# First expert unit: its own table and an earlier gather; one region clear moved to the second body

## The diff under test

The table of the units begun early is filled in two parts. The first part, for unit 0 alone (`EARLY = 1`), is filled at position 14 of the last body but one, from the counts of batches 0 to 4. The second, for units 1 to 4, is filled at position 10 of the last body from the counts of six batches; it has four operations more, which take off what unit 0 took. The rows of unit 0 are gathered at position 8 of the last body, ahead of the scattering of batch 5, and wait in addition for half of the last body's scores and for the cleared regions. The last eighth of the regions is cleared at position 2 of the second body, and no longer at position 9 of the last one.

```diff
+EARLY = 1
...
+LATE_LAST_AT = {**LATE_AT, 14: ['begin']}
-LAST_AT = {..., 8: ['gather_logits', 'soft', 'top'],
+LAST_AT = {..., 8: ['gather_first', 'gather_logits', 'soft', 'top'],
            9: ['prefix'], 10: ['begin']}
...
-    body(B - 2, 0, pre=True, post=True, late=LATE_AT)
+    body(B - 2, 0, pre=True, post=True, late=LATE_LAST_AT)
...
-                if pos == 9:
+                if pos == 9 and not (isinstance(b, int) and b == B - 1):
                     clear(b)
+                if pos == 2 and isinstance(b, int) and b == 1:
+                    clear(B - 1)
...
             def begin(b, par):
-                if isinstance(b, int) and b == B - 3:
-                    fill_begun(nc, dve, table_links, begun_ready, COUNT, const, QR[:, :, :].rearrange("p k n -> p (k n)"), TAKEN, tables)
+                first, units = (0, EARLY) if b == B - 4 else (EARLY, BEGUN - EARLY)
+                fill_begun(nc, dve, table_links, begun_ready, COUNT, const, (QR if first == 0 else SQ)[:, :, :].rearrange("p k n -> p (k n)"), TAKEN, tables, first, units)
...
     link(v.reduce_sum(full, over, AX.X))
+    if again:
+        step = take(NE)
+        link(v.tensor_tensor(full, full, TAKEN[:, :], ALU.subtract))
+        link(v.tensor_copy(step, full))
+        link(v.tensor_tensor(step[:, 0:NE - 1], TAKEN[:, 1:NE], TAKEN[:, 0:NE - 1], ALU.subtract))
+        link(v.tensor_tensor(step, full, step, ALU.subtract))
...
         for t in range(NUNITS):
+            if t == EARLY:
+                sp.wait_ge(begun["begun_ready"], 2)
...
             if t == 0:
                 sp.wait_ge(begun["s_full"], UNITS * B)
-                sp.wait_ge(begun["rows_clear"], 16 * B)
+                sp.wait_ge(begun["rows_clear"], 16 * (B - 1))
+                sp.wait_ge(begun["last_clear"], 16)
...
             if t == 0:
                 pool.wait_ge(begun["begun_ready"], 1)
                 pool.wait_ge(begun["pre_full"], PRE_USES * B)
+                pool.wait_ge(begun["rows_clear"], 16 * (B - 1))
+                pool.wait_ge(begun["last_clear"], 16)
+                pool.wait_ge(begun["s_full"], UNITS * B - UNITS // 2)
...
-            if t == 1:
-                pool.wait_ge(begun["rows_clear"], 16 * B)
+            if t == EARLY:
+                pool.wait_ge(begun["begun_ready"], 2)
...
-        def begin(b, par):
-            if isinstance(b, int) and b == B - 3:
-                gather_rows(0)
-        do["begin"] = begin
+        def gather_first(b, par):
+            gather_rows(0)
+        do["gather_first"] = gather_first
```

More of the change, by code:

```diff
@@ L77 @@
            11: ['top'], 13: ['prefix']}
-LAST_AT = {0: ['chan'], 1: ['chan_add'], 2: ['chan_stats'], 3: ['chan_norm'], 6: ['z3t0', 'z3t1'], 7: ['logits'], 8: ['gather_logits', 'soft', 'top'],
+LATE_LAST_AT = {**LATE_AT, 14: ['begin']}
+LAST_AT = {0: ['chan'], 1: ['chan_add'], 2: ['chan_stats'], 3: ['chan_norm'], 6: ['z3t0', 'z3t1'], 7: ['logits'], 8: ['gather_first', 'gather_logits', 'soft', 'top'],
            9: ['prefix'], 10: ['begin']}
-STEPS = [name for at in (FIRST_AT, EARLY_AT, PRE_AT, POST_AT, LAST_AT) for names in at.values() for name in names] + ['tables']
+STEPS = [name for at in (FIRST_AT, EARLY_AT, PRE_AT, POST_AT, LAST_AT) for names in at.values() for name in names] + ['tables', 'gather_first']
 TAIL_AT = {0: [('chan', B - 2)], 2: [('chan_add', B - 2), ('residual', B - 1)], 3: [('untok0', B - 1)], 5: [('untok1', B - 1), ('residual_rows', B - 1)],
@@ L304, in program @@
         table_links = sem("table_links")
-        rows_clear, x1_ready, x1_links, choices_clear = sem("rows_clear"), sem("x1_ready"), sem("x1_links"), sem("choices_clear")
+        rows_clear, last_clear, x1_ready, x1_links, choices_clear = sem("rows_clear"), sem("last_clear"), sem("x1_ready"), sem("x1_links"), sem("choices_clear")
         x_kept = sem("x_kept")
@@ L407, in clear @@
                              .rearrange("a p e f -> (a p) e f"),
-                             ZERO[:, :].unsqueeze(1).to_broadcast([P, NE, C * ROW])).then_inc(rows_clear, 16)
+                             ZERO[:, :].unsqueeze(1).to_broadcast([P, NE, C * ROW])).then_inc(last_clear if isinstance(b, int) and b == B - 1 else rows_clear, 16)
             def att(b, par, pos, first):
@@ L473, in prefix @@
             def prefix(b, par):
-                pool.wait_ge(rows_clear, 16 * (b + 1))
+                if isinstance(b, int) and b == B - 1:
+                    pool.wait_ge(last_clear, 16)
+                else:
+                    pool.wait_ge(rows_clear, 16 * (b + 1))
                 wait_alone(pool, slot_ready, b + 1, alone)
@@ L1186, in program @@
         begun = dict(begun_ready=begun_ready, rows_known=rows_known, pre_full=pre_full, pre_free=pre_free, q_stored=q_stored, n_stored=n_stored, s_full=s_full,
-                     rows_clear=rows_clear, choices_clear=choices_clear, x1_added=x1_added, x_kept=x_kept, pv_done=pv_done, po_read=po_read, late_free=late_free)
+                     rows_clear=rows_clear, last_clear=last_clear, choices_clear=choices_clear, x1_added=x1_added, x_kept=x_kept, pv_done=pv_done, po_read=po_read, late_free=late_free)
         apart = ExitStack()
@@ L1254, in subtile_of, with fill_begun @@
     return first_block(t) // HALVES
-LINKS_BEGUN = 20
-def fill_begun(nc, dve, table_links, begun_ready, COUNT, const, free, TAKEN, tables):
+LINKS_BEGUN = 20 + 24
+def fill_begun(nc, dve, table_links, begun_ready, COUNT, const, free, TAKEN, tables, first_unit, units):
     v, ALU, AX = nc.vector, mybir.AluOpType, mybir.AxisListType
-    RI, WI, OK, DUMP, FE = tables
-    U, at = BEGUN, [0]
+    RI, WI, OK, DUMP, FE = (x[:, (2 if i != 1 else 1) * first_unit:] for i, x in enumerate(tables))
+    U, at = units, [0]
+    again = first_unit > 0
     def take(*shape):
@@ L1270, in take @@
         return flat if len(shape) == 1 else flat.rearrange("p (a b) -> p a b", a=shape[0])
-    linked = [0]
+    linked = [20 if again else 0]
     def link(i):
@@ L1291, in fill_begun @@
     link(v.tensor_tensor(start, start, full, ALU.min))
-    link(v.tensor_scalar(TAKEN[:, :], start, 0.0, None, ALU.max))
     unit = const("unit")[:, 0:2 * U].rearrange("p (u two) -> p u two", two=2)[:, :, 0]
@@ L1295, in fill_begun @@
     link(v.reduce_sum(expert, held, AX.X))
-    link(v.tensor_tensor(held, held, full.unsqueeze(1).to_broadcast([P, U, NE]), ALU.mult))
+    link(v.tensor_tensor(held, held, (step if again else full).unsqueeze(1).to_broadcast([P, U, NE]), ALU.mult))
     link(v.reduce_sum(passed, held, AX.X))
-    link(v.tensor_tensor(passed, unit, passed, ALU.subtract))
+    if again:
+        link(v.scalar_tensor_tensor(passed, unit, TAKEN[:, 0:1], passed, ALU.add, ALU.subtract))
+        link(v.scalar_tensor_tensor(TAKEN[:, :], start, 0.0, TAKEN[:, :], ALU.max, ALU.add))
+    else:
+        link(v.tensor_tensor(passed, unit, passed, ALU.subtract))
+        link(v.tensor_scalar(TAKEN[:, :], start, 0.0, None, ALU.max))
     link(v.scalar_tensor_tensor(place, expert, float(TOK // (2 * SUB)), passed, ALU.mult, ALU.add))
@@ L1307, in fill_begun @@
     link(v.memset(DUMP[:, 0:2 * U, :], 0.0))
-    assert linked[0] == LINKS_BEGUN
+    assert linked[0] == (LINKS_BEGUN if again else 20)
     dve.sem_inc(begun_ready, 1)
```

## The computation

```python
x = x + _layernorm(_L0_attn_ref(_layernorm(x), ...))       # token diffusion (16 heads), then channel diffusion
xf = _layernorm(x).reshape(-1, 256)                        # 4096 tokens
probs = _softmax(xf @ w_router)                            # 8 experts
topk_w, topk_idx = jax.lax.top_k(probs, 2)
weights = jnp.sum(topk_w[..., None] * one_hot(topk_idx), axis=1)
h = gelu(jnp.einsum('te,ieh->tih', xf, w1) + b1)           # hidden size 1024
out = jnp.sum((jnp.einsum('tih,ihe->tie', h, w2) + b2) * weights[..., None], axis=1)
x = x + _layernorm(out)
```

## The kernel as it stood

| | us |
|---|---|
| median of 3 runs | 1052.12 |
| lowest, highest | 1051.53, 1053.34 |
| the profiled execution: its own time | 1050.32 |
| the profiled execution: its span | 1048.4 |
| TensorE busy | 952.7 (91%) |
| ScalarE busy | 734.6 (70%) |
| VectorE busy | 666.7 (64%) |
| GpSimd busy | 402.5 (38%) |

### One profiled run, no edit

The page is one execution under the profiler, slowest core; times in us unless marked ns, Lnnn a source line. Parts: engine busy times, 40 slices in busy tenths (PEclk is TensorE's granted clock), DMA queues, the critical chain, the costliest instruction groups (busy, mean ns, idle before and its releaser), DMA issues.

```text
span 1048.4 us, 16917 instructions
## 1 busy us (share of the span) xinstructions
PE 952.7 (91%) x5508; PEld 643.9 (61%) x5508; DVE 666.7 (64%) x1882; ACT 734.6 (70%) x1133; POOL 402.5 (38%) x347
## 2 busy tenths in 40 slices
PE   5899999999999999987889999999999999998950
PEld 3234545455454545443588887888888888887850
DVE  4225286564838554464786788666677667678847
ACT  3799788777878777776656675666676666677836
POOL 4101020513222140305136357745554555455436
PEclk9899999999999999999899999999999999999985
DMA  8574716437181784915123355866665455668749
GB/s 285 142 246 82 261 52 215 131 95 267 48 277 50 239 306 112 337 76 194 59 94 101 85 143 133 216 167 171 154 164 146 126 133 126 133 180 229 205 70 281
DMA packets 58207, 171.15 MB, mean 163 GB/s; under 512 B 10512, under 2 KB 27408, under 8 KB 52240
## 3 DMA queue, kind: packets, MB, share of 16 engines
q1 hardware_dynamic: 39210, 138.01, 39.8%
q0 software_dynamic: 18768, 31.76, 16.2%
q10 hardware_dynamic: 150, 0.41, 0.2%
HBM read 98.57 MB, written 71.57 MB: 162 GB/s over the span
## 4 chain that ended last, share of the span: by engine, by line
PE 65%; DVE 15%; ACT 7%; issue 5%; DMA 4%; POOL 3%; SPq 0%; ACTq 0%; DVEq 0%; POOLq 0%
PE PH L1785 14%; PE PO L996 7%; PE PS L1013 7%; PE PB L1079 7%; PE PY L1816 5%; PE PB L1816 4%; ACT E L615 3%; PE PY L1821 3%; PE PA L1044 2%; PE PY L1817 2%; PE PA L1066 2%; PE PB L1817 2%; DVE HP L1726 2%; PE PT L1796 1%; PE PB L1113 1%
## 5 line engine op out<-in xcount | busy, mean ns | idle before, releaser
L615 ACT ACTIVATE E<-PS,VV 128x1024 f32<-128x1024 f32 x256 | 271.2, 1116 | 44.5 <-PE PS L1013 43.4
L1785 PE MATMUL PH<-XP,W1P 128*128 128x512 f32 (+1 forms) x1104 | 229.1, 364 | 12.8 <-DVE HP L1726 7.7
L1785 PEld LDWEIGHTS PH<-XP,W1P 128*128 128x128 f32 x1104 | 181.7, 188 | 54.1 <-DVE HP L1726 12.0
L1553 POOL DMA_INDIRECT choice_rows<-Y,DI x78 | 130.4, 1672 | 115.9 <-DVE Y L1686 93.0
L1013 PE MATMUL PS<-OPB,OPA 102*128 102x512 bf16 x512 | 139.8, 387 | 13.0 <-ACT E L615 7.1
L1726 DVE TENSOR_TENSOR HP<-PH,HP 128x512 fp32r<-128x512 f32 x156 | 106.7, 686 | 60.2 <-ACT HP L1632 59.8
L1627 ACT ACTIVATE PH<-PH,B 128x512 f32<-128x512 f32 (+1 forms) x184 | 107.5, 596 | 48.3 <-PE PH L1785 39.1
L996 PE MATMUL PO<-E,VA 128*32 128x512 f32 x1024 | 137.5, 609 | 0.0
L1013 PEld LDWEIGHTS PS<-OPB,OPA 102*128 102x128 bf16 x512 | 36.6, 98 | 158.2 <-ACT E L615 82.8
L1618 ACT CAST W2P<-WG 128x512 fp32r<-128x512 f32 x92 | 56.7, 621 | 98.2 <-PE PB L1817 64.0
L478 POOL DMA_INDIRECT expert_rows<-PAY,SLOT x64 | 63.0, 984 | 148.1 <-issue 76.8
(11 more groups left out here) (251 smaller groups left out, 1522.4 us busy)
## 6 DMA issues: line engine op xcount, KB each, us to landing
expert_rows<-ZERO SPq DMA_DIRECT2D x8, 4160.0 KB
WG<-experts SPq DMA_DIRECT2D x23, 1152.0 KB, 5.8
WG<-experts SPq DMA_DIRECT2D x23, 1028.0 KB, 5.2
OPB<-q_parts SPq DMA_DIRECT2D x192, 64.0 KB
q_parts<-QP SPq DMA_DIRECT2D x48, 128.0 KB
OPA<-q_parts SPq DMA_DIRECT2D x31, 192.0 KB
choice_rows<-ZERO SPq DMA_DIRECT2D x1, 5120.0 KB, 14.6
X<-x SPq DMA_DIRECT2D x8, 512.0 KB, 8.1
```

The source lines that it names most:

```text
L615: a.activation(E[:, s % 2, h, :, :], PS[:, u % 2, :, :], ACT.Exp, scale=vec("tau_t")[:, 4 * (s // 2) + h:4 * (s // 2) + h + 1]).then_inc(e ...
L1553: g.indirect_dma_start(out=ys, out_offset=IND(ap=DI[:, t % 3, i:i + 1], axis=0), in_=Y[:, t % 2, i, :], in_offset=None, compute_op=ALU.add ...
L1785: last = m.matmul(PH[:, u % BANKS, at:at + w], W1P[:, a, k * HID + c * P:k * HID + c * P + P], XP[:, o, k, 0:w], start=(k == 0 and (a, o) ...
```

## Measured

Change in run time: -0.29%.

| | before | after |
|---|---|---|
| median of 20 runs each, us | 1052.60 | 1048.66 |
| lowest, highest, us | 1050.13, 1056.24 | 1045.77, 1055.29 |
| the profiled execution: its own time, us | 1050.32 | 1046.42 |
| the profiled execution: its span, us | 1048.4 | 1044.6 |
| TensorE busy, us | 952.7 | 949.6 |

The ratio of the times is 0.9971, with a 95% interval of 0.9957 to 0.9984: the change takes off 3.1 us (1052.6 x 0.0029), between 1.7 and 4.5 us.

A forecast was written before the change was run, and what follows sets the result against it. TensorE was taken to wait 5.60 us for unit 0's rows, then VectorE's weight split to set the first product. 5.0 - 0.85 + 0.5 = 4.6 us saved, giving 1047.5 us, range 1044.8 to 1050.3 us.

The forecast's parts named there:

- What takes the place of the wait: At the end of the attention, VectorE's split of weights and rows sets the first product: near 496.3 instead of 501.35, 5.0 us saved.
- The second table, with four operations more: In the last body, four more chained operations of about 0.21 us each delay ScalarE; all of 0.85 us charged.
- 0.5 us given back by the clock behind the idle time: After the removed wait, TensorE no longer works at a granted clock of 0.58; counted as 0.5 us gained.
- The first table and the moved clear cost nothing: First table falls where VectorE is mostly idle; clear lands in the second body at 1% DMA busy; nothing charged.
- The strongest way to end slower: Fills and additional clear delay VectorE's attention work and operand loads, weights' split keeps first product late: about 1054.5 us; slower 0.04.
- Everything later moves forward as a whole: After the first product, everything hangs on the units' order and moves forward as a whole; no separate term.

## Looking back

### Why the prediction was right in the main and where it missed

The main cause of the gain is the wait for unit 0's rows, which is gone. Before, TensorE stood idle for 5.60 us at the end of the attention until the gathered rows landed; after, it has them when it arrives. With the tables and the clear as changed, but the gather back behind the scattering of batch 5, TensorE waited 3.49 us for the rows again and the kernel took 1050.24 us beside 1050.51 us for before (ratio 0.9993, 0.9970 to 1.0017); with the gather ahead of it the ratio is 0.9971 (0.9957 to 0.9984), and 0.9958 (0.9939 to 0.9977) in a second timing. These intervals overlap, so how much of the gain is the gather's own is read from the traces. From the seventh body's clear to the first expert product (the seam) it took 83.95 us before, 82.24 us with only the gather late, and 79.32, 81.11 and 81.04 us with the gather ahead: the gather alone is worth 1.1 to 2.9 us there. The other 1.7 us of the first pair came with the tables and the clear; with the clear moved alone the seam was 82.84 us. None of that showed in the time of these two kernels.

*The forecast.* 4.6 us faster, 1047.5 us (1044.8 to 1050.3). Measured: 3.1 us (1.7 to 4.5) and 4.4 us (2.4 to 6.4), with a median of 1048.66 us. The direction and the time in its range held; the likeliest gain lay just above the interval of the first timing and inside that of the second.

*What takes the place of the wait: the split of the weights, with the first product about 5.0 us sooner.* That held. VectorE ends the weights' split at 493.12 us and the first product follows 2.84 us later; I had reckoned 3.26 us.

*The second table, with four operations more, costs all of its 0.85 us.* This is the step that was mis-sized. The delay itself came as read: ScalarE's wait behind the table grew from 0.76 to 1.59 us, and TensorE's from 0.88 to between 1.65 and 1.70 us in every kernel with the longer table. What I had left out is TensorE's clock. In two of the four traces with the longer table the granted clock fell right behind this wait, to 0.72 in 484 to 490 us, and two score products took 1.03 us instead of 0.61. There the last scores came 2.3 us later than with the old table (72.9 against 70.6 us from the seventh body's clear), and in the other two 0.5 us (71.1 us), by the means of all traces. Of the 4.63 us that the seam gave in the first pair of traces, 3.7 us were left in the pair with light weight loads in the last units, and 2.9 us in the second trace of after against that of before. That the first pair matched the forecast so closely was in part luck: its trace of after is one of the two without the fall. No run took the four operations out again, so the link from the longer wait to the clock is read from the traces: no trace with the old table has the fall, two of four with the new one have it.

The Trainium skill, on the page "TensorE: Matmul & The Clock Gate", in its Part 1 on the clock gate, says that the activity window is free-running, so that one and the same kernel measures different numbers of slow products from run to run. The traces agree: the unchanged kernel after kept 1.00 behind the wait of 1.7 us in one trace and fell to 0.72 in the other.

The Trainium skill, on its page "VectorE: DVE Perf Modes", in the section on the TRN2 errata, says that operations which read SBUF pay a fixed extra cost per instruction. The trace agrees as far as it goes: most operations of the second table on 128x8 take 0.17 us and those on 128x56, with seven times the elements, 0.21 us, so that the four operations more, none of them on more than 128x8, went with 0.82 us more of waiting.

*0.5 us given back by the clock behind the idle time.* It was counted too low as a cost of before. With TensorE kept busy through the wait, the way from the first turn to the first product took 4.06 us, and 5.53 us in before, at 0.58 of the clock: 1.5 us. But most of that was already in my 5.0 us, since I had sized the new chain at full speed; in the first pair of traces the two terms together gave 5.5 us (the 4.63 us of the seam and 0.88 us by which the last scores came later), just their sum of 5.5 us in the forecast.

*The first table and the moved clear cost nothing.* For the table that is shown: VectorE has 6.75 us of idle time behind it. For the clear the trace agrees as to the bodies: from the first body's clear to the seventh's it is 350.65 us with the clear moved alone, against 350.88. But the time of that kernel was 1.0018 of before (0.9998 to 1.0038). A cost of up to 4 us isn't excluded, and it stays open. The last paragraph of this section has a place where it may lie.

*The strongest way to end slower* was that the fills and the additional clear hold up attention work while the split of the weights keeps the first product late. Its first half is what did happen, on a small scale.

*Everything later moves forward as a whole.* It did in the order of the work, but not in the clock. In the first pair of traces the lead grew to 6.7 us by 945 us and dropped to 3.9 us within one unit, as 48 products took 7.42 us at a clock of 0.83 and not 5.92. I had put this term at nothing. The same fall is in the traces of all four kernels with the moved clear and the full weight loads, the one with the clear moved alone among them (the 48 products took 7.43 us), and in neither of the two with the clear in its old place (5.92 us). Whether the moved clear brings it, or the moment at which the last units begin, no run separates. With the weight loads of the last seven units cut to a few columns, the two kernels took 1046.42 and 1042.96 us and their traces had no fall: 3.5 us apart, about as with the full loads (3.1 and 4.4 us). So the times give no sign that the gain is lost there, but with six executions each they don't exclude a loss of 2 us.

### What to carry to other kernels

When a gather waits for a write that it doesn't need, move it ahead of that write, even at the price of a second, smaller table: here, with the tables and the clear that it needed, it took a wait of 5.60 us off the path and brought 3 to 4 us. Before adding small chained operations to an engine, look for whoever waits right behind them: the price isn't only their durations (0.82 us here) but perhaps also what the longer gap does to TensorE's clock (another 1.8 us in two of four traces, a link that is read from the traces and not tested). Don't read a gain of a few us from the ends of two spans: compare distances from a common event, and take more than one trace.

### What the runs showed of the hardware

The clock fell behind a row of short gaps, 0.31, 1.69 and 0.40 us with products between them, in two of four traces, and held in the other two with practically the same gaps (0.31, 1.70 and 0.40 us in one). In the last units a single gap doesn't tell either: the clock fell behind waits of 2.08, 2.62, 2.87 and 3.84 us and held at 1.00 behind waits of 2.46 and 2.50 us.

The eight small scatters of a batch land sooner when no weight load runs beside them. From the last issue to the gather that waits for them it was 5.46 to 6.02 us in the four traces with a load of 1028 KB issued about 2 us ahead of the last scatter, and 3.28 to 3.66 us in the four where that load had gone some 40 us earlier. The moved clear isn't the reason: with it alone the distance was 5.49 us. So issuing a load earlier took 2 us from a wait that had nothing to do with it.

Executions of the one unchanged kernel before lay between 1044.87 and 1054.63 us in one set of 29. Against such a spread a difference of 1 us, such as that of the longer table, is seen in the traces and not in the times.
